# A hybrid attention kernel: the first image's transposes ahead of the constants' products, and all fills on GpSimd

### Which function is being tuned?

```python
x = x + nin(softmax(q k^T / 8) v, wo, bo)       # q, k, v from group_norm(x), 16 images of 1024 tokens x 64
t = t + causal_attention(layernorm(t), Wq, Wk, Wv)
t = t + experts(layernorm(t), gate_w, gate_b, weight1, weight2)   # 32 experts, each takes its top 8 tokens
```

### What was edited?

PE's first piece of the table, the transposes of image 0, no longer waits for the constants' steps; it waits for the loads only. The constants' products go behind it and are written to `values_out` in place of `fin_ps`. The row by ones goes behind `g2`. ACT's copies of the products go behind `xh`, and its copy to `bias_out` ahead of `ws`. DVE's row and split (steps 4) go behind `d`. The waits for step 6 stand ahead of DVE's `wb` and PE's `m1.0`. All eight fills of DVE behind step 4 go to POOL, which does them in a chain together with `ones_f`: each waits until the one before is done. POOL no longer waits for step 6. The turns' other entries keep their order.

```diff
-        pe.wait_ge(const_loaded, ALL_CONST)
-        pe.wait_ge(const_step, 1)
-        pe.matmul(fin_ps[0:C, 0:C], const("wv_t", first), const("wo", first), start=True, stop=True)
...
+        def constant_products():
+
+            pe.wait_ge(const_step, 1)
+            pe.matmul(values_out[0:C, 0:C], const("wv_t", first), const("wo", first), start=True, stop=True)
...
+        def bias_row():
+
+            pe.wait_ge(const_step, 4)
+            pe.wait_ge(ones_set, 1)
+            pe.matmul(values_out[:, 0:C], ones_f[0:1, :], rows[:, 1, :], start=True, stop=True).then_inc(const_step, 1)
...
+                if starts and name == "p1.tr":
+                    pe.wait_ge(const_loaded, ALL_CONST)
+                if starts and name == next(piece for piece, _ in ORDER["pe"] if piece[:3] == "m1."):
+
+                    pe.wait_ge(const_step, 6)
+                    pe.wait_ge(zeroed, 3)
+                    pe.wait_ge(ones_set, FILLS)
+                run(name, n)
+                if starts and name == "p1.tr":
+                    constant_products()
+                if starts and name == "g2":
+                    bias_row()
...
+                if starts and name == "ws":
+                    copy_bias()
+                run(name, n)
+                if starts and name == "xh":
+                    copy_constants()
...
-        nc.gpsimd.memset(ones_f[:, :], 1.0).then_inc(zeroed, 1)
-        pool.wait_ge(zeroed, 1)
-        pool.wait_ge(const_step, 6)
+        fills = [(ones_f[:, :], 1.0), (normed[0][:, :, C - 1:C], 1.0), (normed[1][:, :, C - 1:C], 1.0)]
+        fills += [(keys_hi[q][C:C + 1, :].bitcast(F32), 1.0) for q in range(2)]
+        fills += [(queries_lo[2][q][C:P, :].bitcast(F32), 0.0) for q in range(2)]
+        fills += [(g["pooled"][C:C + 1, :, :], 1.0), (g["pooled"][0:C, :, :], 0.0)]
+        for k, (tile, value) in enumerate(fills):
+            if k > 0:
+
+                pool.wait_ge(ones_set, k)
+            nc.gpsimd.memset(tile, value).then_inc(ones_set, 1)
...
-        V.memset(g["pooled"][0:C, :, :], 0.0)
-        V.memset(g["pooled"][C:C + 1, :, :], 1.0)
-        for q in range(2):
-            V.memset(keys_hi[q][C:C + 1, :].bitcast(F32), 1.0)
-            V.memset(queries_lo[2][q][C:P, :].bitcast(F32), 0.0)
-            ins = V.memset(normed[q][:, :, C - 1:C], 1.0)
-        ins.then_inc(ones_set, 1)
...
+                if starts and name == "wb":
+
+                    dve.wait_ge(const_step, 6)
+                run(name, n)
+                if starts and name == "d":
+                    constants_on()
```

More of the change, by code:

```diff
@@ L399, in attention_part @@
     ALL_CONST = 16 * len(const_loads)
+    FILLS = 9
     def turns(eng, emit):
@@ L698, in values @@
             mm.then_inc(values_done[s], 1)
-        pe.wait_ge(const_loaded, ALL_CONST)
-        pe.wait_ge(const_step, 1)
-        pe.matmul(fin_ps[0:C, 0:C], const("wv_t", first), const("wo", first), start=True, stop=True)
[L704 to L713, removed]
+        def constant_products():
+            pe.wait_ge(const_step, 1)
+            pe.matmul(values_out[0:C, 0:C], const("wv_t", first), const("wo", first), start=True, stop=True)
+            pe.matmul(values_out[0:1, C:2 * C], const("bv", first), const("wo", first), start=True, stop=True)
+            for r in (first, second):
+                pe.matmul(values_out[r, 2 * C:3 * C], centred[:, 0, :], centred[:, 1, :], start=True, stop=True)
+                mm = pe.matmul(values_out[r, 3 * C:4 * C], centred[:, 2, :], ident_f[0:C, 0:C], start=True, stop=True)
+            mm.then_inc(const_step, 1)
+        def bias_row():
+            pe.wait_ge(const_step, 4)
+            pe.wait_ge(ones_set, 1)
+            pe.matmul(values_out[:, 0:C], ones_f[0:1, :], rows[:, 1, :], start=True, stop=True).then_inc(const_step, 1)
         def experts(entry, n):
@@ L729, in emit @@
                     experts(name, n)
-                else:
-                    run(name, n)
+                    continue
+                starts = n.trip is None and n.first == 0
+                if starts and name == "p1.tr":
[9 more added lines that the diff above has]
+                    bias_row()
         turns(pe, emit)
@@ L848, in exponentials, with copy_constants, copy_bias @@
                                  scale=SCALE).then_inc(exp_done, 1)
[L850 to L859, removed]
+        def copy_constants():
+            act.wait_ge(const_step, 2)
+            nc.scalar.copy(w_out[1][0:C, 0:C], values_out[0:C, 0:C])
+            nc.scalar.copy(w_out[1][C:P, C:P], values_out[0:C, 0:C])
+            for r in (first, second):
+                nc.scalar.copy(w_out[2][r, r], values_out[r, 3 * C:4 * C])
+            for c in (first, second):
+                nc.scalar.copy(m2_raw[:, c], values_out[:, 2 * C:3 * C])
+            nc.scalar.activation(rows[:, 1, :], values_out[0:1, C:2 * C], ACT.Copy).then_inc(const_step, 1)
+        def copy_bias():
+            act.wait_ge(const_step, 5)
+            nc.scalar.copy(bias_out[:, :], values_out[:, 0:C]).then_inc(const_step, 1)
         act.wait_ge(const_loaded, ALL_CONST)
-        act.wait_ge(ones_set, 1)
         def emit(i):
@@ L1034, in _ @@
         V.memset(gate_bd[:, :], 0.0).then_inc(zeroed, 1)
-        dve.wait_ge(zeroed, 2)
+        dve.wait_ge(zeroed, 1)
         dve.wait_ge(const_loaded, ALL_CONST)
@@ L1046, in _, with constants_on @@
             V.tensor_copy(qk_raw[:, k, :].rearrange("p (r c) -> p r c", c=C), twice(name))
[L1047 to L1051, removed]
-        V.memset(g["pooled"][0:C, :, :], 0.0)
-        V.memset(g["pooled"][C:C + 1, :, :], 1.0)
-        for q in range(2):
-            V.memset(keys_hi[q][C:C + 1, :].bitcast(F32), 1.0)
-            V.memset(queries_lo[2][q][C:P, :].bitcast(F32), 0.0)
-            ins = V.memset(normed[q][:, :, C - 1:C], 1.0)
-        ins.then_inc(ones_set, 1)
+        def constants_on():
+            dve.wait_ge(const_step, 3)
+            V.tensor_tensor(rows[:, 1, :], rows[:, 1, :], rows[:, 0, :], ALU.add).then_inc(const_step, 1)
+            V.tensor_copy(m2_hi[:, :], m2_raw[:, :]).then_inc(zeroed, 1)
+            dve.wait_ge(zeroed, 2)
+            V.tensor_tensor(m2_lo[:, :], m2_raw[:, :], m2_hi[:, :], ALU.subtract).then_inc(zeroed, 1)
         def emit(i):
```

### What does the profiler show before the change?

One profiled execution on the slowest core, in us unless ns is written; L12 is line 12 of the kernel. 1 busy time (PEld: TensorE's weight loads), 2 busy tenths in 40 slices (PEclk: granted clock), 3 DMA queues, 4 the chain that ended last, 5 costly groups with the idle time before them and its releaser, 6 DMA issues. The chain is left out here.

```text
span 910.4 us, 14858 instructions
## 1 busy us (share of the span) xinstructions
PE 803.0 (88%) x4406; PEld 472.7 (52%) x4406; DVE 571.4 (63%) x1501; ACT 506.7 (56%) x1096; POOL 365.1 (40%) x280
## 2 busy tenths in 40 slices
PE   1577799999999999999999999999999997756286
PEld 1233456565656565656565656565656553434155
DVE  4436577777777777777777777777776754461224
ACT  1224457676767676767676767676767673623220
POOL 0026263636363636363636363636363635100000
PEclk9999699999999999999999999999999998967558
DMA  1000000101010101010101010101010011010699
GB/s 46 0 1 12 1 12 2 42 1 42 1 43 1 42 1 41 0 41 1 41 0 41 0 41 3 38 5 35 7 33 10 21 61 39 1 30 1 129 235 245
DMA packets 62998, 30.54 MB, mean 34 GB/s; under 512 B 35280, under 2 KB 60272, under 8 KB 62960
## 3 DMA queue, kind: packets, MB, share of 16 engines
q1 hardware_dynamic: 62959, 30.05, 13.4%
HBM read 15.23 MB, written 10.49 MB: 28 GB/s over the span
## 5 line engine op out<-in xcount | busy, mean ns | idle before, releaser
L994 DVE TENSOR_REDUCE neg_max<-maxima_in 128x1 f32<-128x1024 f32 (+7 forms) x256 | 252.1, 985 | 94.5 <-PE maxima_in L653 90.9
L847 ACT ACTIVATE probs<-scores 128x512 f32<-128x512 f32 (+3 forms) x464 | 233.2, 541 | 118.9 <-PE scores L680 107.2
L909 POOL TENSOR_TENSOR prob_sum<-prob_sum,probs 128x1024 f32<-128x1024 f32 x96 | 228.3, 2378 | 8.8 <-ACT probs L847 0.6
L653 PE MATMUL maxima_in<-keys,queries 128*128 128x512 f32 (+3 forms) x496 | 172.4, 421 | 17.2 <-DVE neg_max L994 14.4
L680 PE MATMUL scores<-queries,keys 128*128 128x512 f32 (+3 forms) x464 | 173.8, 375 | 0.0
L653 PEld LDWEIGHTS maxima_in<-keys,queries 128*128 128x128 f32 x496 | 85.7, 200 | 89.6 <-DVE neg_max L994 57.0
L695 PE MATMUL values_out<-probs,x_sb 128*64 128x512 f32 x512 | 129.3, 612 | 0.0
L883 POOL TENSOR_TENSOR ln<-ln_mv,eps_ln 128x8 f32<-128x8 f32 x32 | 6.5, 203 | 297.6 <-DVE ln_mv L1028 297.6
L678 PE MATMUL scores<-queries_lo,keys_hi 65*128 65x512 f32 x256 | 110.5, 432 | 2.2 <-DMA queries_lo<-max_rows 1.2
L680 PEld LDWEIGHTS scores<-queries,keys 128*128 128x128 f32 x464 | 91.0, 196 | 8.5
L695 PE MATMUL values_out<-probs,normed 128*64 128x128 f32 (+3 forms) x480 | 84.6, 441 | 0.1
(11 more groups left out here) (170 smaller groups left out, 1097.4 us busy)
## 6 DMA issues: line engine op xcount, KB each, us to landing
x_sb<-in_x SPq DMA_DIRECT2D x16, 256.0 KB, 2.8
u_all<-u_sb SPq DMA_DIRECT2D x16, 256.0 KB, 2.5
t_scratch<-t SPq DMA_DIRECT2D x16, 256.0 KB, 2.9
total<-t_scratch SPq DMA_DIRECT2D x16, 256.0 KB, 4.8
w_sb<-in_w SPq DMA_DIRECT2D x1, 2080.0 KB
logits_scratch<-logits SPq DMA_DIRECT2D x32, 64.0 KB, 2.1
lg<-logits_scratch SPq DMA_DIRECT2D x4, 512.0 KB, 3.5
out<-total SPq DMA_DIRECT2D x16, 128.0 KB, 2.2
```

What stands on the lines that cost most here:

```text
L653: mm = pe.matmul(maxima_in[:, lo:lo + w * P], weights, keys[s][q][:, h * HALF:h * HALF + w * P], start=not diagonal, stop=True, skip_group ...
L847: nc.scalar.activation(of(probs[:, t % NP, :]), shape(scores[:, bank_of(s, u), 0:w]), ACT.Exp, scale=SCALE).then_inc(exp_done, 1)
L909: nc.gpsimd.tensor_tensor(prob_sum[:, :], before, probs[:, t % NP, :], ALU.add).then_inc(rows_added, 1)
L994: V.tensor_reduce(neg_max[s][:, at:at + 1], maxima_in[:, HALF - widths[0] * P:HALF + widths[1] * P], AX.X, ALU.max, negate=True).then_inc( ...
```

### How fast was the old version?

| | |
|---|---|
| median of three runs | 911.75 us (911.56 to 914.85) |
| the profiled execution: its time, its span | 912.31 us, 910.4 us |
| busy over the span: PE, PEld, DVE, ACT, POOL | 803.0, 472.7, 571.4, 506.7, 365.1 us |
| granted TensorE clock, mean | 0.944 |

### What did the forecast say?

The start was taken as pure latency, a chain of waits: constants' steps (4.9 us) and DVE's fills (7.0) leave it, together 12.0 us off the 911.75 us median, giving 899.8 us, range 896.5 to 904.2.

### Did it help?

Run time went down by 1.0%.

The changed kernel takes 901.2 us (median of 5 runs, 900.68 to 904.92) against 912.29 us for the kernel before (5 runs, 911.56 to 914.85). The ratio is 0.9897, 95% interval 0.9877 to 0.9916: 11.1 us less, where 12.0 was forecast. The profiled execution took 901.2 us, with a span of 899.4.

The account below looks back on a forecast made before the run.

Parts of the forecast that it names:

- The chain of latencies, and the shift that reaches the end one for one: Start-up: image 0 passes between waiting engines, so about 12.0 us gained there shortens the whole kernel by as much.
- The transposes' start: PE's first piece, awaiting only loads, starts at 6.50 us instead of 18.52, a gain of 12.04 with 6.48 as release.
- `xh`, "a gap of 0.11, then 0.58 us": ACT's first copy of image 0 follows the transposes, which end at 7.59, and runs from 7.70 to 8.28 us.
- "DVE's copies of `qk_raw` end at 8.12, so they are clear by 0.2 us.": Before `bn` on DVE: these copies finish before its start at 8.32 us and do not delay it.
- The split beneath `g2`: DVE's row and split, 0.70 us between `d` and `ve`, mostly lie beneath PE's `g2`; about 0.05 us shows.
- The fills on GpSimd: Eight chained fills ahead of POOL's `pw` end at 7.8 us, 4.5 us in hand, so cost nothing.
- the low bound: A 1024-element fill on POOL takes about 0.91 us, from POOL's smaller fills and DVE's fill of that length.
- the prediction's rival of a fill at twice VectorE's price: Long POOL fills take 1.82 us, the chain ends at 13.3, `pw` is 1.0 us late: 900.8 us, chance 0.05.
- `bias_row`, `copy_bias`, `xc` and the waits for step 6 at nothing: Moved PE and ACT pieces (0.68 us, about 0.21 us, `xc`) and added waits are hidden by existing waits: no cost.
- The clock: TensorE's lower-level stretches may shift in dense work, by 3 us either way; a larger change had chance 0.06.

Follow-up runs that it names:

- The two parts alone: Kernel before with only the eight fills moved to GpSimd: 904.58 us; changed kernel with those fills back on VectorE, ahead of bn: 906.68 us.
- the tripled fills: Changed kernel with the six long fills on GpSimd done three times, 21 links in all: 906.92 us, ratio 0.9963.
- early load, late fills: Changed kernel with ScalarE's wait for the constants behind its first copy, and the two pooled fills behind the first power on GpSimd: 898.59 us.
- The runs with the late fills: Changed kernel with the two pooled fills behind the first power: 900.24 us; with ScalarE's wait for constants also behind its first copy: 898.59 us.
- the doubled ones: Changed kernel with the six long fills on GpSimd done twice, 15 links in all: 902.96 us, ratio 0.9897.
- the last two: Early load, late fills, plus transposes awaiting only image 0 and first constant, bn before casts: 898.9 us; then pooled fills behind the bias addition: 897.02 us.
- the run with the early table load: Changed kernel with ScalarE waiting for the constants behind its first copy of image 0, not ahead of it: 899.53 us, ratio 0.9874.
- fills-only run: Kernel before with only the eight fills moved from VectorE to a chain on GpSimd: 904.58 us, ratio 0.9919.

### Why was the prediction right, point by point?

**The chain of latencies, and the shift that reaches the end one for one.** Right. The power moved by 11.26 us, the first score product by 11.22, and the 639 us of the loop are the same to 0.10. The two parts alone, and the tripled fills the other way, moved it as the sum of their terms says.

**The transposes' start.** 6.50 forecast, 6.05 measured; the constants landed earlier in this execution. -0.45 us, and that is luck: 6.50 was read from a profile whose landing is among the latest of the eleven, and these 0.45 us hide a part of the term that follows.

**`xh`, "a gap of 0.11, then 0.58 us".** This is the term that was mis-sized. The start of the transposes to `xh` took 2.50 us and not 1.20, as the table load lay between them. The timeline of before has this load too, at 0.74 us, ahead of all waits, and I took its place as given; I costed the moved instructions, and did not ask what belongs to whichever of them comes first. +1.30 us on the path, of which 0.80 is the load's own price, since VectorE's copies would have held `bn` in its place. With both costs taken away (early load, late fills) the power comes 5.71 us behind the transposes' start (6.31 to 12.02), where the forecast had 5.83 and the changed kernel has 6.99. So the rest of the listed chain was sized right.

**"DVE's copies of `qk_raw` end at 8.12, so they are clear by 0.2 us."** Wrong in itself, hidden in the result: they ended at about 8.45. A fill on GpSimd holds VectorE's copies and `tensor_scalar` of the constants and its casts to bf16, all from SBUF to SBUF. The runs with the late fills and with the doubled ones show it, and the last two show it at another place. The prediction looked at what GpSimd would cost itself and in its queue, and not at what it does to its neighbour. The Trainium skill, "SBUF — State Buffer", section "Who interferes with whom", says that VectorE in a two-port mode, which copies, casts and `tensor_scalar` can enter if their operands allow it, and GpSimd exclude each other for the whole instruction, and that whichever issues first gets through. The traces agree, with the cast of the identity at 0.92 to 1.04 us beside a fill and 0.21 to 0.23 without; in the other direction one fill of `pooled` took 1.18 us in the run with the early table load, where its fellow took 0.95, which fits this. Not every cast is held: the one to fp32r, `m_hi`, took 0.21 beside a running fill. The section also says that a VectorE instruction with two inputs in SBUF is not in the way of a GpSimd instruction that only writes; `m_lo`, at 0.29 us beside a running fill in the tripled run and 0.29 in the earlier trace rows, agrees.

**The split beneath `g2`.** Right: `ve` starts 0.04 us behind `g2`'s end, and the split ends at 12.70, hidden. From `bn` to the power the forecast had 4.01 us, measured 3.87: -0.14. With the two above, -0.45, +1.30 and -0.14 make +0.71, the power at 13.04 and not 12.33.

**The fills on GpSimd.** Right, with the low bound: the six long ones took from 1.44 to 7.41, so 0.995 us a link against the 1.05 of the sum. Two small errors offset each other: the fill itself takes 0.95 (0.91 forecast), and the wait between two fills 0.05 (0.14, taken from a chain of adds). The chain ended at 7.4 (7.8 forecast). So the prediction's rival of a fill at twice VectorE's price (1.82 us) is out: it is 0.95 us on GpSimd and 0.91 on VectorE. That the power is held from a chain end of about 12.3 on was not reached by doubling, and was by tripling.

**`bias_row`, `copy_bias`, `xc` and the waits for step 6 at nothing.** Right: the power to the first score product is 34.00 us before and 34.04 after. The first `m1.0` came 0.09 us later against the projections, which is all that the three waits added in front of it can have cost.

**The clock.** The bound of 3 us either way held. Score products followed each other after 0.43 us, the lower level, for 4.43 us (from 47.08 to 51.51) and not for the 6.14 of the earlier trace rows. At the prediction's 0.46 us for each microsecond this gives an estimate of 0.8, and the stretch up to image 0's row sums is 0.72 shorter. Behind the first score product 1.13 us were gained up to image 1, and 1.49 lost in the last 64 products. How it is spread over runs follows below.

### What carries over to other kernels?

A start-up of single waits is worth its length; it pays to list it row by row, and to ask for each of its waits which of several inputs it truly needs (here one constant out of six). When a piece becomes an engine's first, look at what the engine does once and unseen, such as the load of ScalarE's table, and try that first instruction with one wait only; here the load then went ahead of it. Fills moved to an idle GpSimd are not free beside VectorE's copies and casts; put them where VectorE waits or works on PSUM.

### What did the runs show of the hardware that was not expected?

**The place of the table load.** It took 1.28 us in every kernel, at 0.74 us where the first ScalarE instruction had one wait, and behind the transposes where it had two.

**A fill on GpSimd and VectorE.** Two copies of 64x32 took 0.36 us alone and 2.01 beside fills, a cast of 128x128 to bf16 0.21 and 1.04, three `tensor_scalar` of 64x64 0.57 and 1.35. The statistics of `proj_ps` (0.68 to 0.70), the split's subtraction, and the cast to fp32r in the split (0.21, in the tripled run's rows above) were not held, nor were two `tensor_scalar` that read PSUM (0.16 and 0.21 from 14.04 us on, beside the same fill).

**What varies behind the head goes with the clock's level.** At the start of image 0's scores the products follow each other after 0.43 us (1.2 GHz), and then after 0.23. In the fills-only run the first spacing lasts 3.6 us, and image 1's row sums come 70.99 us behind the first score product; in the changed kernel 4.4 and 71.59; before 6.1 and 72.72; with the fills doubled 6.6 and 73.20. All eleven profiles fall into this order: the longer the stretch from the first score product to image 0's row sums (24.6 to 26.0 us), the longer the next one up to image 1 (46.4 to 47.2). From image 1 to image 15 all eleven took 638.9 to 639.1 us. So what differs between the profiles, other than the head, lies ahead of image 1 or behind image 15, where PE has gaps. Single runs of one kernel spread over 0.8 to 6.7 us. That it is the clock which spreads them too is argued from the one profile of each kernel, and was not shown by profiles of several runs of the same.
